# Delta rule: the transposes for the next iteration's inverse stand later in VectorE's list

**Profiler page.** One profiled execution on the slowest core, in us unless ns is written; L12 is line 12 of the kernel. 1 busy time (PEld: TensorE's weight loads), 2 busy tenths in 40 slices (PEclk: granted clock), 3 DMA queues, 4 the chain that ended last, 5 costly groups with the idle time before them and its releaser, 6 DMA issues. The chain is left out here.

```text
span 3108.2 us, 62003 instructions
## 1 busy us (share of the span) xinstructions
PE 2808.2 (90%) x18884; PEld 1821.2 (59%) x18884; DVE 2166.3 (70%) x5438; ACT 1421.5 (46%) x4087; POOL 1752.5 (56%) x4461
## 2 busy tenths in 40 slices
PE   4569999999999999999999999999879959999988
PEld 3346666666666666666666666666665534444355
DVE  4568888888888887888878888888571147666431
ACT  2335555555555555555555555555351103556611
POOL 1577777777777777777777777777412033330000
PEclk9789999999999999999999999999989978999989
DMA  1112122122122122122121221221020033311000
GB/s 60 43 42 68 43 52 64 42 54 60 49 60 50 49 54 60 49 54 55 44 63 49 50 62 45 57 55 38 17 70 33 0 107 85 86 50 38 2 1 27
DMA packets 265880, 154.39 MB, mean 50 GB/s; under 512 B 219488, under 2 KB 238944, under 8 KB 264672
## 3 DMA queue, kind: packets, MB, share of 16 engines
q1 hardware_dynamic: 264384, 149.60, 18.6%
q10 hardware_dynamic: 1152, 0.69, 0.1%
HBM read 116.52 MB, written 33.29 MB: 48 GB/s over the span
## 5 line engine op out<-in xcount | busy, mean ns | idle before, releaser
L887 POOL TENSOR_TENSOR gd_tmp<-gd_W,gd_dg 128x60 f32<-128x60 f32 (+24 forms) x1984 | 547.9, 276 | 348.6 <-DMA gd_dg<-lt_blocks 197.6
L890 POOL TENSOR_TENSOR gd_W<-gd_W,gd_tmp 128x60 f32<-128x60 f32 (+24 forms) x1984 | 562.6, 284 | 155.7 <-POOL gd_tmp L887 0.2
L480 PE MATMUL bank<-xnT,gd_wvz 128*128 128x512 f32 x1024 | 482.7, 594 | 3.1 <-DVE gd_cvv L927 3.1
L927 DVE SCALAR_TENSOR_TENSOR gd_cvv<-bank,gd_cw,gd_cvv 128x511 f32<-128x511 f32 (+2 forms) x384 | 284.6, 741 | 68.0 <-ACT gd_cvv L732 65.6
L927 DVE SCALAR_TENSOR_TENSOR gd_kq<-bank,gd_cw,gd_kq 128x511 f32<-128x511 f32 (+2 forms) x384 | 287.0, 748 | 19.3 <-ACT gd_kq L727 8.5
L1878 DVE TENSOR_REDUCE at_mx<-bank 128x1 f32<-128x512 f32 (+3 forms) x352 | 208.7, 637 | 81.5 <-PE bank L1654 71.5
L480 PEld LDWEIGHTS bank<-xnT,gd_wvz 128*128 128x128 f32 x1024 | 185.6, 191 | 134.9 <-issue 123.7
L517 PE MATMUL bank<-gd_wo,gd_gated 128*128 128x256 f32 x1040 | 261.1, 385 | 1.7 <-DVE x L1013 0.9
L468 PE MATMUL bank<-xnT,gd_wkq 128*128 128x512 f32 x512 | 232.6, 597 | 13.3 <-DMA gd_wkq<-in_w_kq 8.7
L1753 ACT ACTIVATE at_prob<-bank 128x512 f32<-128x512 f32 x320 | 180.0, 596 | 112.5 <-PE bank L1670 62.4
L798 ACT ACTIVATE gd_qss<-bank,gd_gt 128x128 f32<-128x128 f32 x384 | 119.9, 363 | 236.4 <-PE bank L601 236.4
(11 more groups left out here) (215 smaller groups left out, 6087.7 us busy)
## 6 DMA issues: line engine op xcount, KB each, us to landing
gd_gm<-decay_rows SPq DMA_DIRECT2D x64, 512.0 KB, 3.7
gd_dg<-lt_blocks SPq DMA_DIRECT2D x256, 128.0 KB, 2.6
q_parts<-at_parts SPq DMA_DIRECT2D x24, 384.0 KB, 3.6
at_qp<-q_parts SPq DMA_DIRECT2D x8, 1152.0 KB
gd_wvz<-in_w_vz SPq DMA_DIRECT2D x16, 512.0 KB, 3.6
lt_blocks<-gd_Nt SPq DMA_DIRECT2D x256, 32.0 KB, 1.7
xt_blocks<-gd_W SPq DMA_DIRECT2D x256, 32.0 KB, 2.0
gd_XTa<-xt_blocks SPq DMA_DIRECT2D x256, 32.0 KB, 2.1
```

The costliest lines, as they stand in the source:

```text
L480: last = nc.tensor.matmul(PJ[m % 2][:], wvz[:, c, m * D:(m + 1) * D], xnT[:, c, b * T:(b + 1) * T], start=(c == 0), stop=(c == CK - 1))
L887: nc.gpsimd.tensor_tensor(part, W[:, 0:rows, s:s + 1].broadcast_to((P, rows, cols)), dg[:, s:s + 1, s + 1:].broadcast_to((P, rows, cols)), ...
L890: last = nc.gpsimd.tensor_tensor(W[:, 0:rows, s + 1:], W[:, 0:rows, s + 1:], part, ALU.add)
L927: return nc.vector.scalar_tensor_tensor(dst[:, s:], bank[:, 0:T - s], cw[b][:, n, k:k + 1], dst[:, s:], ALU.mult, ALU.add)
```

**Starting point.**

- median of 3 runs: 3123.46 us (3123.32 to 3126.64)
- profiled execution, its own time: 3109.98 us
- span of its trace: 3108.2 us
- TensorE matmul busy: 2808.2 us, 90%
- TensorE weight load busy: 1821.2 us, 59%
- VectorE busy: 2166.3 us, 70%
- GpSimd busy: 1752.5 us, 56%
- ScalarE busy: 1421.5 us, 46%
- mean granted TensorE clock: 0.967

**Task.**

```python
def step(S, inp):
    q_t, k_t, v_t, b_t, d_t = inp
    Sk = jnp.einsum('bhi,bhipj->bhpj', k_t, S)
    dv = b_t[..., None] * (v_t - Sk)
    upd = jnp.einsum('bhi,bhpj->bhipj', k_t, dv)
    S = S * d_t[:, :, None, :, None] + upd
    o = jnp.einsum('bhi,bhipj->bhpj', q_t, S)
    return (S, o)
...
rms = jax.lax.rsqrt(jnp.mean(out * out, axis=-1, keepdims=True) + EPS_RMS)
out = out * rms * norm_w
out = out.reshape(Bq, Tq, VD) * jax.nn.silu(z)
y = jnp.einsum('btd,cd->btc', out, W_out)
```

**Modification.**

`first_blocks` for the next iteration leaves its place between `prepare_norms` and `scale_u(1)` and stands between `add_y(.., 1)` and the last `attend`.

```diff
@@ -1120,8 +1120,6 @@
                 right_side(1)
                 if keys is not None:
                     prepare_norms(*keys)
-                if values is not None:
-                    first_blocks(*values)
                 scale_u(1)
                 taps_of_values(0)
                 update(1)
@@ -1150,6 +1148,8 @@
                 if values is not None:
                     gate_z(*values, 1)
                 add_y(it, before, 1)
+                if values is not None:
+                    first_blocks(*values)
                 if keys is not None:
                     attend(keys, 1)
             iterations(dve, body)
```

**Forecast.** GpSimd's loop (33.02 us) was taken to bound the kernel before; the move lifts TensorE and VectorE's iteration from 32.49 by 0.88 to 33.37 us. The excess 0.35 us over 61 iterations gives 3123.5 + 21 = 3144 us, range 3129 to 3155.

**Outcome.** Change in run time: +0.85%.

| | before | after |
|---|---|---|
| median | 3123.32 us (5 runs, 3112.12 to 3126.64) | 3145.00 us (5 runs, 3140.28 to 3150.55) |
| profiled execution / its span | 3109.98 / 3108.2 us | 3140.28 / 3138.5 us |
| VectorE busy | 2166.3 us | 2169.6 us |
| TensorE matmul busy | 2808.2 us | 2805.0 us |
| mean granted TensorE clock | 0.967 | 0.967 |

The changed kernel takes 1.0085 of the time before, 95% interval 1.0067 to 1.0103: it is slower by 21.7 us in the medians. The busy time of no engine grew by anything near that, so the time is waiting. The profiled execution of before, 3109.98 us, was quicker than each of its five timed runs, and the two traces differ by more than the medians, 30.3 us.

The account below looks back on a forecast made before the run.

Parts of the forecast that it names:

- GpSimd's loop, 33.02 us a turn: In the delta rule, GpSimd's substitution with its transfers writes a result every 33.02 us and holds back the faster loop.
- the iteration's own 32.49 us: TensorE and VectorE's delta-rule iteration takes 32.49 us between pairs of first blocks where VectorE waits for no inverse.
- That the move would remove nothing: Ahead of the second chunk's u scaling, VectorE would wait 1.53 us instead of 0.65, and nothing would start earlier.
- That the wait for XTa would go, and be worth little: Ahead of the first blocks, the 17.5 us wait in 24 places goes, as its data have some 19 us more.
- That all 0.88 us would land: Ahead of the last triangle, VectorE is never idle down to the T1 copy, so the pair's whole 0.88 us delays it.
- the t1 product would not come later through Xe: At TensorE's t1 product: the pair ends about 1318.96 us, ahead of that product at 1319.8, so Xe delays nothing.
- GpSimd's loop would get slack: In the delta rule, GpSimd's 33.02 us loop mostly gets slack once the other iteration takes 33.37 us.
- The sum, 61 x 0.35 = 21 us: Over 61 delta-rule iterations, 0.35 us each above GpSimd's 33.02 us adds 21 us to 3123.5 us.
- the iteration's own period becomes 33.37 us: TensorE and VectorE's delta-rule iteration grows from 32.49 by 0.88 to 33.37 us, above GpSimd's 33.02 us.
- The prediction's other way: Half of 0.88 us lands on VectorE's path, iteration 32.9 us: about 3123 us, or 3115; chance within 0.2% 0.13.

**Why the prediction was right, and which terms of its sum were mis-sized.**

**The main cause.** The change puts the pair of transposes, 0.92 us an iteration, on the path of TensorE and VectorE, by standing in the stretch of VectorE's list that has no idle time; from there it delays VectorE's copy of the t1 product, the T1 copy, for which TensorE waits 1.65 us instead of 0.73. Where nothing else interferes that makes the period 33.42 us instead of 32.50. With GpSimd's substitution shortened by 4 of its 31 steps in both kernels the whole of it shows: 33.57 against 32.65 us a period, 62.8 us in the medians and 54.6 us between the traces. With the whole substitution 33.57 stand against 33.00 us a period, and 21.7 us show in the medians, since GpSimd's substitution with its transfers held the kernel before at 33.00 us already, and so covered 0.35 of the 0.92 us.

**What held the kernel before.** The prediction said that GpSimd's loop, 33.02 us a turn, and not the iteration's own 32.49 us, set the pace. This was right. One turn of it in the timeline of before, from one result going out to the next (SyncE's queue and GpSimd):

```profile
1286.48 1.02 POOL L865 TENSOR_TENSOR gd_nk<-gd_n,gd_halves 128x4 f32<-128x4 f32 x1
1286.55 2.54 SPq L401 DMA_DIRECT2D xt_blocks<-gd_W  x4
1287.47 1.64 POOL L870 TENSOR_TENSOR gd_rms<-gd_ms,gd_halves 128x8 f32<-128x8 f32 x1
1289.18 1.90 POOL L872 TENSOR_TENSOR gd_O<-gd_O,gd_rms 128x1024 f32<-128x1024 f32 x1
1289.23 1.99 SPq L388 DMA_DIRECT2D lt_blocks<-gd_Nt  x4
1291.04 2.36 POOL L860 TENSOR_TENSOR gd_gm<-gd_gm,lowmask 128x1024 f32<-128x1024 f32 x1
1292.49 1.71 SPq L394 DMA_DIRECT2D gd_dg<-lt_blocks  x4
1293.36 0.60 POOL L880 TENSOR_TENSOR gd_W<-eye 128x256 f32<-128x256 f32 x1
1294.31 1.84 SPq L408 DMA_DIRECT2D gd_XTa<-xt_blocks  x4
1296.71 0.24 POOL L887 TENSOR_TENSOR gd_tmp<-gd_W,gd_dg 128x31 f32<-128x31 f32 x1 [2.74 <-DMA gd_dg<-lt_blocks]
...
1318.85 3.18 SPq L401 DMA_DIRECT2D xt_blocks<-gd_W  x4
```

This turn took 32.3 us; the mean of 60 is 33.02 us. The transfers out and in take 10.2 us of it (1286.55 to 1296.71) and the substitution 22.1 us. During the transfers GpSimd works 7.5 us on other things and then waits 2.74 us for `gd_dg`. GpSimd is busy only 56% of the whole span, and 74% of the delta rule's stretch (200 to 2246 us), and yet its loop sets the pace: the rest of a turn is this wait, 3.2 us on average, and the short gaps between its dependent steps, which no busy share counts. Leaving 4 of the 31 steps out made the kernel before 38.9 us faster in the medians, 29.6 us in the traces, and did nothing to the changed kernel's period; this shows the switch of the bound. Undisturbed periods stayed at 32.50 us, so it was the lateness of GpSimd's results that went and nothing else.

**That the move would remove nothing.** The prediction said that the pair came out of a gap in which VectorE waited for TensorE's solve anyway. Right: the wait there grew from 0.65 to 1.46 us. VectorE takes its list in order, so the work was free only because the next entry could not start. The Trainium skill says so of the queues (PSUM — Partial Sum Buffer, section "Engine vs sequencer instructions": those of ScalarE, VectorE and GpSimd are strict first in, first out); the trace agrees, as the T1 copy, ready or not, stood 0.9 us later behind the moved pair.

**That the wait for XTa would go, and be worth little.** VectorE waited ahead of the pair for the diagonal inverses coming back into XTa. Right in both. It was 17.5 us in 24 places before, and none after the first iterations. With the pair put where VectorE is idle before the last output, the wait is gone too, without the added 0.92 us, and the time did not fall (ratio 1.0004, 0.9991 to 1.0017). GpSimd's results went out one in 33.16 us there, and TensorE waited 20.8 us in 28 places for the outputs that GpSimd scales, beside one wait of 13.9 us at the start, instead of 17.9 us in 24. A bound of one loop on another can't be lifted by letting one of its results be needed later.

**That all 0.88 us would land.** Right, and 0.92 us was measured in undisturbed iterations (32.50 to 33.42). The prediction also said that the t1 product would not come later through Xe, the pair's result, and that GpSimd's loop would get slack. Both were right: that product starts 0.92 us after the pair's end, and GpSimd, which had waited 0.5 us in all for VectorE's `gd_ms`, now waits 154.7 us.

**The sum, 61 x 0.35 = 21 us, and the luck in it.** The medians give 21.7 us, but two terms of the sum were mis-sized. The step "the iteration's own period becomes 33.37 us" took undisturbed iterations for all, and 0.88 us for 0.92. The loop's two turns (36.2 us each) and the last 16 iterations (33.5 and 33.8 us) come on top once GpSimd no longer sets the pace, and the mean is 33.57 us. So the difference to the kernel before is 0.56 us a period and not 0.35, which makes 33.2 us in 59 periods. The second is the time outside the periods, which the sum left out: 2.7 us more at the start, where the first inverse comes late and TensorE then waits 13.8 us for GpSimd, 0.4 us more in the last three iterations, and 5.9 us less behind the delta rule. Together the traces differ by 30.3 us.

That the medians differ by less comes at least in part from the runs of the kernel before, which took 3112 to 3127 us in the comparison, while its profiled execution took 3109.98 us and its median in 19 runs beside the experiments was 3114.17 us. The changed kernel was not timed beside these. An estimate: with the shortened substitution it has the same period and took 3138.08 us there, and its trace is 5.3 us shorter than that of the changed kernel; this gives some 3143 us, 29 us above the kernel before. So the direction and the mechanism were right, but that 3144 us was forecast and 3145 us measured is in part luck: the changed kernel lost some 30 us in the traces, and how much of the gap to 21.7 us is spread of the runs was not settled.

**The threshold in small steps.** The prediction's other way held that with only half of the 0.88 us on the path the iteration would stay under GpSimd's 33.02 us and the time unchanged. With one transpose moved onto the busy stretch and the other into idle time, the loss was 10.1 us. One transpose alone cost 0.59 us and put undisturbed periods at 33.09 us, just above. The time of that kernel fits a threshold and a straight line equally well. Its mean period fits the threshold better: it rose by 0.22 us for the first 0.59 us, and by 0.35 us for the next 0.33 us. What separates the two beyond doubt is the shortened substitution in both kernels.

The Trainium skill's advice (Perfetto Trace Analysis, section "Optimization Strategy") is to look for the gaps on the engine that one optimizes for, and for what each of them waits on. Here the largest wait of TensorE's matmuls for another engine's result, 43.7 us for the T1 copy, grew to 94.3 us, and that agrees with where the time went. That the gap is TensorE's does not say that it bound before the change: with it at its old 0.73 us the kernel still gained 38.9 us in the medians from a shorter substitution alone.

**What to carry to other kernels.**

Where two loops run side by side and hand results to each other, read the period of each by itself, in stretches where it waits for nothing, before costing a move: the time is the larger of the two, and a cost on the faster loop is paid only above the difference. Who waits for whom tells which loop binds; while the other loop waits for nothing, a wait that goes away when the list is reordered is not a gain to be had. And small work in an engine's list is free where the engine's next entry is waiting for another engine, at whatever distance from its use: between two places that are both early enough, take the one with idle time behind it.

**What the runs showed that was not expected.**

- GpSimd's loop does not hold the iteration evenly. Before, most periods were 32.5 to 34 us, and six of the 62 behind the first were of 34.4 us or more, two of them at the turns of the hardware loop, the longest 36.38 us, where TensorE waited 1.31 us for the `gd_O` that GpSimd scales. With the pair ahead of the last output there were ten, up to 36.85 us, and again two of them at the turns. The mean stayed at 33.0 to 33.1 us in both.
- The period of 36.38 us is 3.9 us longer than an undisturbed one, while the waits of TensorE and VectorE for GpSimd's results in it are 1.31 and 0.50 us. TensorE's mean granted clock was 0.91 in it, and 0.95 in the one of 34.92 us, so a part of each ran at the 1.2 GHz level; in the undisturbed ones it was 1.00, the 2.4 GHz level. With the pair ahead of the last output it was 0.91 to 0.95 in nine of the ten long periods. So a late result of GpSimd seems to cost more than the wait for it; which of the two comes first was not tested.
- A single transpose of 0.43 us cost 0.59 us a period in VectorE's list, and a pair of them, 0.87 us, cost 0.92 us.
- At the turns of the hardware loop, once in 16 iterations, the changed kernel lost 2.7 to 2.8 us (36.15 and 36.19 against 33.42 us). At the first of them the trace shows TensorE idle for 2.5 us, ScalarE for 2.0 and VectorE for 1.7 with nothing that released them; with the pair in the old place and a shortened substitution the loss was 3.35 and 2.14 us.
